# Holding back 18 of 32 key tiles of an attention layer until the last chunk of the graph layer below it

### Which function is being tuned?

```python
h = relu(layernorm(x))
agg = adj @ h
msg = relu(agg @ W_msg.T + b_msg)
x = x + gru_cell(msg, h, W_ih, W_hh, b_ih, b_hh)
h = relu(layernorm(x))
n = norm(h, axis=1, keepdims=True)
cos = beta * (h @ h.T) / (n @ n.T + 1e-7)
x = x + softmax(cos + (1.0 - adj) * -1e9, axis=1) @ h
```

### Which lines change?

Tiles 14 to 31 get slots from 128 on, one per slot; tiles 0 to 13 go one in 7 slots instead of one in 3. The slots of the tiles become

```diff
--- before.py
+++ after.py
@@ -31,18 +31,19 @@
 STEP = {
     "h turned": -3, "hT": -2, "sums taken": -3, "msg product": 2, "msgT": 1, "r, z and hn products": 3,
     "r, z and hn": 4, "reset part": 4, "in product": 4, "candidate's argument": 5, "candidate": 7, "kept part": 7,
-    "gru turned": 8, "residual": 8, "centred": 9, "norms": 11, "invert": 11, "h1": 12, "keys turned": 14,
-    "keys high": 12, "keys low": 12, "norms kept": 11,
+    "gru turned": 8, "residual": 8, "centred": 9, "norms": 11, "invert": 10, "refined": 11, "inverted": 12, "h1": 13,
+    "keys turned": 15, "keys high": 13, "keys low": 13, "norms kept": 12,
 }
 LAST_STEP = {
-    "h turned": -5, "hT": 0, "sums taken": 0, "msg product": 0, "msgT": 0, "r, z and hn products": 0,
-    "r, z and hn": 0, "reset part": 0, "in product": 1, "candidate's argument": 1, "candidate": 2, "kept part": 2,
-    "gru turned": 5, "residual": 4, "centred": 5, "norms": 5, "invert": 8, "h1": 10, "keys turned": 10,
-    "keys high": 11, "keys low": 10, "norms kept": 8,
+    "h turned": -4, "hT": -2, "sums taken": 0, "msg product": 1, "msgT": 1, "r, z and hn products": 2,
+    "r, z and hn": 2, "reset part": 2, "in product": 3, "candidate's argument": 3, "candidate": 3, "kept part": 4,
+    "gru turned": 5, "residual": 5, "centred": 6, "norms": 7, "invert": 9, "refined": 10, "inverted": 11, "h1": 12,
+    "keys turned": 13, "keys high": 13, "keys low": 13, "norms kept": 11,
 }
-LAG = 2
-SPACING, TAIL_SPACING = 3, 2
-ADD, EXP, WEIGH, MASK_LEAD = (1, 0), (2, 1), (6, 4), 5
+LAG, LAST_LAG = 1, 1
+SPACING, TAIL_SPACING = 7, 1
+HELD = 18
+ADD, EXP, WEIGH, MASK_LEAD = (1, 0), (2, 0), (6, 2), 7
 SUMMED = NT - R
 
 
@@ -55,8 +56,9 @@
 
     slots, s = [], 0
     for t in range(NT):
-        first = NPC * (t // R + 1) + steps(t // R)["keys turned"] + LAG
-        s = max(s + (SPACING if s < NPIECE else TAIL_SPACING), first)
+        lag = LAG if t // R < NCH - 1 else LAST_LAG
+        first = max(NPC * (t // R + 1) + steps(t // R)["keys turned"] + lag, NPIECE if t >= NT - HELD else 0)
+        s = max(s + (SPACING if t < NT - HELD else TAIL_SPACING), first)
         slots.append(s)
     return slots
 
@@ -241,10 +243,14 @@
     TILE_AT = {s: t for t, s in enumerate(SLOT)}
     LAST = SLOT[-1] + 9
 
-    MASK_SLOT = [SLOT[R * g] - MASK_LEAD for g in range(NCH)]
+    def mask_freed(g):
+
+        return SLOT[R * (g - MRING + 1) - 1] if g >= MRING else 0
+
+    MASK_SLOT = [min(SLOT[R * g] - MASK_LEAD, mask_freed(g) + 14 if g >= MRING else NPIECE) for g in range(NCH)]
     AT = {step: {NPC * (g + 1) + steps(g)[step]: g for g in range(NCH)} for step in STEP}
     FLAG_SLOT = NPIECE + LAST_STEP["norms kept"]
-    MASK_LOAD = [max(MASK_SLOT[g] - 8, SLOT[R * (g - MRING + 1) - 1] + 3 if g >= MRING else 0) for g in range(NCH)]
+    MASK_LOAD = [max(MASK_SLOT[g] - 8, mask_freed(g) + 5 if g >= MRING else 0) for g in range(NCH)]
 
     def after(stage):
 
@@ -527,6 +533,9 @@
             for _ in range(3):
                 newton(y, t, h)
 
+        def both_roots():
+            return ln_y[:, 0:2 * R], ln_t[:, 0:2 * R], ln_h[:, 0:2 * R]
+
         def layer_norm0(m):
             t0, t1 = GROUPS[m]
             group = slice(t0, t1)
@@ -641,10 +650,18 @@
 
         def invert(g):
 
-            y, t, h = ln_y[:, 0:2 * R], ln_t[:, 0:2 * R], ln_h[:, 0:2 * R]
+            y, t, h = both_roots()
             dve.wait_ge(s_n2, g + 1)
             link(nc.vector.tensor_scalar(ln_va[:, R:2 * R], n2[:, :], 1e-30, None, ALU.max))
-            rsqrt(y, ln_va[:, 0:2 * R], t, h)
+            guess_rsqrt(y, ln_va[:, 0:2 * R], h)
+            newton(y, t, h)
+
+        def refine():
+            newton(*both_roots())
+
+        def inverted(g):
+
+            newton(*both_roots())
             if g:
                 dve.wait_ge(s_h1, g)
             nc.vector.tensor_scalar(h_scale[:, :], ln_y[:, 0:R], H_SCALE, None, ALU.mult).then_inc(s_hs, 1)
@@ -724,6 +741,10 @@
                 residual(AT["residual"][s])
             if s in AT["invert"]:
                 invert(AT["invert"][s])
+            if s in AT["refined"]:
+                refine()
+            if s in AT["inverted"]:
+                inverted(AT["inverted"][s])
             if s in AT["norms kept"]:
                 keep_norms(AT["norms kept"][s])
             if s in AT["keys low"]:
```

### Where does the old version spend its time?

The page is one execution under the profiler, slowest core; times in us unless marked ns, Lnnn a source line. Parts: engine busy times, 40 slices in busy tenths (PEclk is TensorE's granted clock), DMA queues, the critical chain, the costliest instruction groups (busy, mean ns, idle before and its releaser), DMA issues.

```text
span 366.2 us, 4908 instructions; the slowest of 8 cores (354.4 to 366.2 us)
## 1 busy us (share of the span) xinstructions
PE 312.7 (85%) x1133; PEld 144.8 (40%) x1133; DVE 279.6 (76%) x552; ACT 207.7 (57%) x365; POOL 40.6 (11%) x36
## 2 busy tenths in 40 slices
PE   0199929987999799989998999899989998943994
PEld 0044404443444344444444444444444444311462
DVE  3889997987788798969887989798879887176301
ACT  0639054746784588558845885588458843442300
POOL 1000000000031103110311031103110211022000
PEclk9999987999999999999999999999999999995655
DMA  5979869983799579947994799479947960000000
GB/s 129 332 278 289 283 225 286 323 316 116 236 292 339 169 211 321 328 173 243 304 337 150 238 298 340 161 235 321 336 142 267 295 242 0 1 1 0 2 0 33
DMA packets 11407, 78.68 MB, mean 215 GB/s; under 512 B 1520, under 2 KB 1520, under 8 KB 2032
## 3 DMA queue, kind: packets, MB, share of 16 engines
q1 hardware_dynamic: 11088, 78.32, 66.2%
q10 hardware_dynamic: 288, 0.00, 0.0%
HBM read 78.06 MB, written 0.26 MB: 214 GB/s over the span
## 4 chain that ended last, share of the span: by engine, by line
PE 33%; DVE 27%; DMA 15%; issue 11%; ACT 10%; DVEq 2%; ACTq 0%; SPq 0%
DMA adj_ring<-adj_t 15%; PE ps L825 7%; PE ps L916 4%; PE ps L819 4%; DVE hT L584 4%; DVE split_lo L571 4%; PE ps L821 4%; PE ps L820 4%; PE ps L805 4%; DVE ln_t L521 3%; ACT h L442 3%; PE ps L792 2%; ACT z L417 2%; ACT sq L427 2%; DVE ln_y L522 2%
## 5 line engine op out<-in xcount | busy, mean ns | idle before, releaser
L571 DVE SCALAR_TENSOR_TENSOR split_lo<-adj_ring,split_hi 128x1024 f16<-128x1024 f32 x98 | 121.5, 1267 | 18.4 <-ACT split_hi L375 13.7
L375 ACT ACTIVATE split_hi<-adj_ring 128x1024 f16<-128x1024 f32 x98 | 100.3, 1049 | 32.2 <-DMA adj_ring<-adj_t 29.9
L819 PE MATMUL ps<-split_hi,h_hi 128*128 128x512 f16 x196 | 75.5, 385 | 7.1 <-DVE split_lo L571 7.1
L820 PE MATMUL ps<-split_lo,h_hi 128*128 128x512 f16 x196 | 75.4, 385 | 0.0
L821 PE MATMUL ps<-split_hi,h_lo 128*128 128x512 f16 x196 | 75.1, 383 | 0.0
L805 PE MATMUL ps<-adj_ring,h 128*128 128x512 f32 x120 | 57.8, 625 | 17.2 <-ACT h L364 17.2
L350 POOL TENSOR_TENSOR p_sum<-p_sum,p 128x512 f32<-128x512 f32 x28 | 39.4, 1407 | 291.7 <-ACT p L454 291.5
L916 PE MATMUL ps<-p,h 128*128 128x512 f32 x64 | 38.8, 692 | 4.4 <-ACT p L454 4.3
L805 PEld LDWEIGHTS ps<-adj_ring,h 128*128 128x128 f32 x120 | 22.6, 199 | 40.2 <-issue 40.1
L454 ACT ACTIVATE p<-p,p_bias,logit_scale_of_keys 128x512 f32<-128x512 f32 x32 | 25.6, 805 | 17.1 <-DVE p L691 17.0
L819 PEld LDWEIGHTS ps<-split_hi,h_hi 128*128 128x128 f16 x196 | 19.4, 99 | 37.0 <-issue 20.2
(11 more groups left out here) (98 smaller groups left out, 301.0 us busy)
## 6 DMA issues: line engine op xcount, KB each, us to landing
adj_ring<-adj_t SPq DMA_DIRECT2D x64, 1024.0 KB, 8.8
mask_ring<-adj_t SPq DMA_DIRECT2D x8, 1024.0 KB, 11.8
xs<-x_nodes SPq DMA_DIRECT2D x1, 1280.0 KB, 11.6
xs<-x_nodes SPq DMA_DIRECT2D x1, 512.0 KB, 7.4
wT<-weights_t SPq DMA_DIRECT2D x1, 448.0 KB, 18.4
xs<-x_nodes SPq DMA_DIRECT2D x1, 256.0 KB, 2.9
out_nodes<-x_rest SPq DMA_DIRECT2D x1, 256.0 KB, 3.0
bias<-biases ACTq DMA_DIRECT2D x1, 3.5 KB, 3.1
```

The costliest lines, as they stand in the source:

```text
L375: nc.scalar.activation(split_hi[:, splits(n) % SPLIT, :, :], piece(n), ACT.Copy, scale=A_SCALE).then_inc(s_hi, 1)
L571: nc.vector.scalar_tensor_tensor(out=split_lo[:, slot, :, :], in0=piece(n), scalar=A_SCALE, in1=split_hi[:, slot, :, :], op0=ALU.mult, op1 ...
L819: nc.tensor.matmul(AGG[c % 2], lhsT=h0_hi[:, j, :], rhs=hi, start=j == 0, stop=False)
L820: nc.tensor.matmul(AGG[c % 2], lhsT=h0_hi[:, j, :], rhs=lo, start=False, stop=False)
```

### How long did it take before?

| | us |
|---|---|
| time, median of 3 runs (lowest to highest) | 371.93 (371.66 to 372.59) |
| span of the profiled execution, slowest core (core 1) | 366.2 |
| spans of the 8 cores in it | 354.4 to 366.2 |
| TensorE busy | 312.7 (85%) |
| VectorE busy | 279.6 (76%) |
| ScalarE busy | 207.7 (57%) |
| GpSimd busy | 40.6 (11%) |
| DMA | 78.68 MB, mean 215 GB/s |

### What was expected?

The prediction took TensorE to bound the stream, with the tail leaving it mostly idle at a falling clock. From 371.9 us it took 13 us off the stream and 5 us off the tail: 354 us, range 344 to 366 us.

### Did it help?

Slower: a run takes 3.9% more time than it did.

| | before | after |
|---|---|---|
| time, median of 4 runs each, us | 372.05 | 384.11 (383.91 to 384.44) |
| ratio after / before, 95% interval | | 1.039 [1.034, 1.044] |
| span of the profiled execution, slowest core, us | 366.2 | 382.9 |
| last chunk's sums taken, median of 8 cores (lowest to highest), us | 311.3 (307.1 to 314.5) | 320.9 (319.5 to 321.9) |
| from there to the last turn of the output, median (lowest to highest), us | 43.7 (42.3 to 50.0) | 54.8 (53.5 to 55.9) |

The last chunk's sums divide the span: before them runs the stream of pieces, behind them the tail. Ten tiles left the stream, and it got 9.6 us longer on the median core; ten tiles came to the tail, and it got 11.1 us longer. The slowest core of before had the longest tail of its eight, 50.0 us, so the spans of the slowest cores differ by less, 16.7 us.

The account below looks back on a forecast made before the run.

Parts of the forecast that it names:

- The stream is bound by TensorE, so 15 us of work less is 13 us of time less: Stream of adjacency pieces: TensorE, busy 34.70 of 36 us, loses ten tiles of 1.5 us each; gain counted as 13 us.
- the DMA could follow: Loads in the stream: 6% less time asks for about 280 GB/s, against 264 GB/s before and 308 GB/s reached elsewhere.
- TensorE keeps its clock in the tail, and the last tiles get 9 us shorter: Tail: some 40 us of TensorE work keeps 2.4 GHz nearly to the end; four last tiles and denominators about 9 us shorter.
- The chain gets 4 us longer behind the tiles: Last chunk's chain in the tail: its steps queue behind tiles in each engine's order, some 4 us longer.
- The forecast's own way to the other side, 378 us: DMA-paced stream gains only 4 us; tail chain waits behind tiles and clock falls, adding 10 us; slower given chance 0.09.

### Why the forecast of 354 us was wrong

**Main cause.** The change took ten tiles (15 us of TensorE work) out of the stream and the stream did not get shorter, because TensorE then waited instead, for data and for the steps of the chunks' chains. Then the new places of the masks and of the chunks' steps made the stream 10 us longer, and in the tail the ten tiles, in front of the last chunk's steps, made it longer by 11 us in the median core. With only the tiles, the last chunk's steps and the tail's order changed, and steps and masks of the stream as before, the kernel took 1.019 [1.011, 1.028] of the time before, with all of the change 1.039 [1.034, 1.044]: about half of the loss is the tiles' move, half the places in the stream.

**The stream is bound by TensorE, so 15 us of work less is 13 us of time less.** This step failed. The stream got 9.6 us longer in place of 13 us shorter; some 10 us of that are the places of masks and steps, below, and the 13 us simply did not come. TensorE was the fullest engine (34.70 of 36 us), and that reading was right for the work that was there. What was not asked is what comes next. Two kernels on the same chip, with the steps and masks of before in the stream and the same tail steps, differ in the ten tiles (and the slot of one mask's load at the stream's end): with them in the stream the last chunk's sums were taken at 310.4 us, with them in the tail at 310.7 us. TensorE was busy 205.03 and 192.80 us of the 210 from 95 to 305 us (core 6), and its waits for other engines rose from 7.2 to 15.6 us (median).

Two things ended the waits. The loads are one: with the tiles in the tail and the loads' bytes halved the last sums came at 304.5 us. Their mean of 264 GB/s hid that ScalarE already waited for data before (11.9 us from 95 to 305 us on core 6, 11.0 us in the median); that the DMA could follow, as 6% less time asks for 280 GB/s, compared means, and in the page before the rate falls from over 300 GB/s to under 180 once a chunk. The other is the chain of a chunk, whose steps go through VectorE and ScalarE in order, behind splits, masks and exponentials of tiles, while TensorE, lighter by its tiles, comes to its own steps sooner: 11.3 us of waits stayed with half the bytes, 7.6 of them for the chain's steps. How the two share the missing 13 us is not shown, as the halved loads may help the kernel with 24 tiles in its stream as well.

**Mask places and chunk steps were given no price.** They stood at nothing in the sum, without a reason, and cost 10 us of the stream, about 2% of the time. The page before shows the price of one mask, 2.3 us of VectorE, eight times; where it stood was not looked at. Before, every mask of the stream was reduced at step 11 of a chunk, shortly before the two pieces that need no splitting. The change spreads them over steps 1 to 15. In the kernel before, masks moved to those steps (and the eighth from the tail into the stream) delayed the last sums from 311.3 to 320.7 us. In the changed kernel, putting back the masks alone or the steps alone gave 0 to 4 us (last sums 321.1 and 317.3 us for 320.9), both together 10 us (310.7). We read this so: VectorE and ScalarE take their steps in order, one late step is enough to keep TensorE waiting, and undoing one of two delays uncovers the other. A stronger example: with 8 tiles held, and the eight masks reduced at steps 7 and 9, twice two in one chunk, the stream took 38 us longer, and putting the masks back took that away.

**The timeline's most visible wait was not the cause.** In the changed kernel TensorE waited 2.17 us for h1, formed on ScalarE behind the next chunk's sums. With h1 put back one step the kernel still took 1.035 [1.029, 1.041] of the time before, and the waits stayed at 18.7 us, at other steps. The same order in the kernel before took 1.002 [0.997, 1.008] of its time, though its profiled execution had the last sums some 4 us later: the order may be a part of the loss, and is not the main one.

**TensorE keeps its clock in the tail, and the last tiles get 9 us shorter.** Right in kind: the granted clock was 0.90 and 0.76 where it had been 0.50, and from the last chunk's keys to the end it took 21.8 us for 27.2 (slowest cores), so 5.4 us, not 9. That gain was there only against the slowest core, which the forecast had read: on the others the clock had fallen less and the tail took 42.3 to 44.5 us for 50.0. In the stream it went the other way, which the forecast did not see: after waits of about 2 us the clock fell once in most chunks, and it was 0.95 from 95 to 305 us for 1.00. Of 210 us that is at most some 10 us of full-speed work, an estimate from these two numbers. It came with the places: with steps and masks of the stream put back the clock was 1.00 again.

**The chain gets 4 us longer behind the tiles.** Too small: from the last sums to the keys' high part it went from 27.6 us to 39.2 us (slowest cores), 11.6 us. Ten tiles before that point are 15 us of TensorE, yet most of the loss lies on VectorE and ScalarE. The chain of waits after, core 6 (start us, us, what), from the squared norms to h1 (POOL is GpSimd):

```profile
342.76 2.89 POOL p_sum L356
...
346.40 0.69 DVE ln_va L655
...
348.89 1.06 DVE ln_t L527
350.05 0.18 DVE ln_y L528
...
350.52 0.75 DVE p L708
...
352.21 0.75 DVE p L708
...
354.40 0.98 DVE h_scale L667
...
357.18 0.75 DVE p L708
...
358.35 1.27 ACT h L448 x4
```

and the same stretch before, core 1:

```profile
330.98 0.99 DVE ln_va L646
...
336.01 0.18 DVE h_scale L650
...
336.33 1.29 ACT h L442 x4
```

Norms to h1 took 5.4 us (330.98 to 336.33) and takes 12.0 us (346.40 to 358.35). Dividing the inverse roots lets tiles' adds (p, L708) in between their parts, and h1, placed a step behind them, waits on ScalarE for the exponential of a tile whose add comes after the scale on VectorE: the scale is there at 355.38 us, h1 starts at 358.35. That is 6.6 of the 11.6 us. The other 5 lie before: from the last sums to the norms it was 19.6 us and is 24.5, and there the chain of waits after goes over the products of two tiles on TensorE (2.8 us from 323.82, 1.5 us from 331.31) and the GpSimd add above. The new steps alone do not make the tail long, it takes the ten tiles with them: in all six kernels measured with 18 tiles held the tail was 52 to 57 us on every core; in those with 8 held, with the steps of before or with the new ones, it was 41 to 45 us on the cores whose mean clock in it was 0.80 or more and 47 to 50 on those with 0.75 or less.

The forecast's own way to the other side, 378 us, had the size of the tail right (10 us longer, measured 11.1) and the rest not: the stream gained nothing instead of 4 us, and the clock in the tail did not fall as before.

What stays open, as none of it was tried: how the 6 to 10 us that came with half the bytes divide between the loads' rate and the stops of the ring, and whether the kernel with 24 tiles in its stream would gain them too; whether a mask's place costs by its reduction alone or also by its load, which moved with it; where 14 tiles would stand best among the chunks' steps; how much of the tail would be left with 18 tiles under the last chunk's old steps, or if h1 stood directly behind the scale.

### What carries over to other kernels?

An engine that is 96% busy may bind only by its last few per cent: before counting its saved work as time, look for the next waits (data late on another engine, a chain of fixed length) and price them. In a static schedule of in-order queues a step's place is a cost of its own: a 2.3 us operation can cost more than a microsecond more at one step than at another (eight of them, 9.4 us), and when two places are wrong, undoing one may show little, so undo them together first and separately afterwards. Work moved into an idle stretch is not free there if that stretch is a chain of dependent steps: ask what each step will stand behind.

### What did the runs show of the hardware?

Small VectorE operations in the tail took several times their usual time while GpSimd added up probabilities. GpSimd's adds after, core 6, from the timeline:

```profile
342.76 7.15 POOL L356 TENSOR_TENSOR p_sum<-p_sum,p 128x512 f32<-128x512 f32 x4 [2.69 <-ACT p L460]
```

They end at 349.91 us; the VectorE product of two small tiles that began at 348.89 ended at 349.94 us, 1.06 us for work that the next small operation of the chain shows at 0.18 us. The Trainium skill, "SBUF — State Buffer", section "SBUF: two separate sides", says that VectorE and GpSimd share a pair of ports under an exclusive lock, which a VectorE operation with two inputs in SBUF needs too, and that whoever comes second is blocked to the end of the other's instruction. The trace agrees: the delayed operation ends with GpSimd's add. It happened before too, twice in the last chunk's inverse roots (0.99 and 1.16 us, core 1). With 18 tiles in the tail 14 of them are added by GpSimd there, beside the inverse roots that h1 waits for.

The granted clock of TensorE fell to 1.2 GHz (0.50 from 208 to 211 us, core 6 after) behind a wait of 2.17 us in a stream that was otherwise dense, and stayed there for about 3 us; after a wait of 2.88 us in the run with old steps and masks it also fell, and in other chunks after waits of 1 to 2 us it did not.
